# A transformer layer on 8 cores: the prologue of attention regrouped by chunks of 512 tokens

**Profile.** The page is one execution under the profiler, slowest core; times in us unless marked ns, Lnnn a source line. Parts: engine busy times, 40 slices in busy tenths (PEclk is TensorE's granted clock), DMA queues, the critical chain, the costliest instruction groups (busy, mean ns, idle before and its releaser), DMA issues.

```text
span 3209.3 us, 52366 instructions; the slowest of 8 cores (3186.5 to 3209.3 us)
## 1 busy us (share of the span) xinstructions
PE 2860.9 (89%) x15010; PEld 1181.3 (37%) x15010; DVE 1892.1 (59%) x3111; ACT 1223.1 (38%) x2062; POOL 650.0 (20%) x1060
## 2 busy tenths in 40 slices
PE   2689999999479999999805999999999999999997
PEld 0233333333123333333302444444444444444443
DVE  5377777776437777777603555555555455555562
ACT  1257777777226777777701111111111111111110
POOL 1333333331024555554200000000000000000000
PEclk9889999999779999999957999999999999999998
DMA  8444333332714444443355444444443333233321
GB/s 231 118 119 107 107 107 107 107 94 77 197 41 121 126 126 127 128 127 114 95 116 136 64 81 77 79 65 79 77 83 76 65 77 81 74 65 82 79 60 46
DMA packets 367568, 315.76 MB, mean 98 GB/s; under 512 B 213056, under 2 KB 318400, under 8 KB 366272
## 3 DMA queue, kind: packets, MB, share of 16 engines
q1 hardware_dynamic: 367296, 312.41, 40.1%
HBM read 212.99 MB, written 49.02 MB: 82 GB/s over the span
## 4 chain that ended last, share of the span: by engine, by line
PE 35%; DVE 8%; SPq 3%; issue 3%; DMA 1%; ACT 1%; DVEq 0%; ACTq 0%
PE psD L1192 14%; PE psU L1174 11%; PE psG L1174 7%; PE psO L1151 3%; DVE gup L1285 1%; DVE fst L1239 1%; DVE x L1235 1%; DVE fmv L1252 1%; SPq L1109 1%; DVE h L1248 1%; DVE h L1264 1%; SPq L1086 0%; SPq L1079 0%; DMA xqT<-xq 0%; DMA gqT<-gupq 0%
## 5 line engine op out<-in xcount | busy, mean ns | idle before, releaser
L870 DVE TENSOR_REDUCE nmx<-S 128x1 f32<-128x512 f32 (+3 forms) x1280 | 765.8, 609 | 275.7 <-PE S L737 156.8
L921 ACT ACTIVATE PT<-S 128x512 bf16<-128x512 f32 (+3 forms) x1280 | 665.2, 531 | 328.0 <-PE S L753 154.6
L1174 PE MATMUL psG<-w8g,xqT 128*128 128x512 fp8e4 x2048 | 464.6, 380 | 77.8 <-DMA xqT<-xq 66.1
L1225 ACT ACTIVATE gates<-psG,fg 128x1024 f32<-128x1024 f32 x128 | 142.6, 1114 | 928.4 <-PE psG L1174 928.0
L737 PE MATMUL S<-KT,QT 96*128 96x512 bf16 (+3 forms) x1280 | 460.0, 360 | 35.5 <-DVE nmx L870 27.2
L1174 PE MATMUL psU<-w8u,xqT 128*128 128x512 fp8e4 x2048 | 464.5, 380 | 15.8 <-DVE gup L1285 15.8
L1192 PE MATMUL psD<-w8d,gqT 128*128 128x512 fp8e4 x2048 | 449.6, 380 | 13.0 <-DMA gqT<-gupq 13.0
L753 PE MATMUL S<-QT,KT 128*128 128x512 bf16 (+3 forms) x1280 | 444.3, 347 | 12.9 <-ACT PT L921 11.2
L1285 DVE TENSOR_TENSOR gup<-psU,gates 128x1024 f32<-128x1024 f32 x128 | 156.5, 1223 | 460.8 <-PE psU L1174 460.8
L238 PE MATMUL S<-hT,wqb 128*128 128x512 bf16 x1024 | 370.7, 380 | 6.4 <-DVE qtmp L253 6.4
L1206 POOL TENSOR_TENSOR aT<-uT,rT 128x1024 bf16<-128x1024 f32 x32 | 77.8, 2430 | 1424.7 <-DMA rT<-r_scr 1424.7
(11 more groups left out here) (102 smaller groups left out, 2717.8 us busy)
## 6 DMA issues: line engine op xcount, KB each, us to landing
wr<-wgT SPq DMA_DIRECT2D x64, 512.0 KB, 4.5
wr<-wuT SPq DMA_DIRECT2D x64, 512.0 KB, 4.3
wr<-wdT SPq DMA_DIRECT2D x64, 512.0 KB, 4.0
xb<-x SPq DMA_DIRECT2D x32, 512.0 KB, 5.7
wq<-wqp SPq DMA_DIRECT2D x16, 1024.0 KB, 8.8
u_scr<-uS SPq DMA_DIRECT2D x64, 256.0 KB, 3.0
uT<-u_scr SPq DMA_DIRECT2D x32, 512.0 KB, 6.3
rT<-r_scr SPq DMA_DIRECT2D x64, 256.0 KB, 12.0
```

Source lines behind the costliest of these rows:

```text
L870: vector.tensor_reduce(out=nmx[U % 2][:, a:a + 1], in_=bank(n % 2, w), axis=AX.X, op=ALU.max, negate=True).then_inc(m_max, 1)
L921: scalar.activation(out=pt(p, Q, hd, j, off), in_=bank(2 + n % 2, 512, off), func=AF.Exp).then_inc(e_exp, 1)
L1174: mm = tensor.matmul(out=ps[:, 512 * n:512 * (n + 1)], lhsT=xqT[t % 2][:, 128 * k: 128 * k + 128], rhs=wsb[:, a:a + 512], start=(k == 0), ...
```

**Starting point.**

| what | us |
|---|---|
| median of 3 runs | 3225.18 (3223.22 to 3229.16) |
| the profiled execution: its time | 3210.87 |
| its span, slowest core (core 5) | 3209.3 |
| TensorE busy in it | 2860.9 (89%) |
| VectorE, ScalarE, GpSimd busy | 1892.1, 1223.1, 650.0 |
| first attention matmul, first sequence | 161.68 after the span's start |
| first attention matmul, second sequence | 951.81 |

**Reference program.**

```python
h = _layernorm(x)
q = concat([heads(h @ Wq), rope(heads(h @ Wqr))])      # 16 heads, 64 + 32
latent = h @ Wkvd                                      # 256
k = concat([heads(latent @ Wku), rope(h @ Wkr) for all heads])
v = heads(latent @ Wvu)
p = exp(causal(q k^T / sqrt(96)) - rowmax)
x = x + (p v / (sum(p) + exp(lobo_log))) @ Wo
h2 = act_quant(_layernorm(x))
x = x + act_quant(silu(h2 @ wg^T) * (h2 @ wu^T)) @ wd^T  # ternary weights
```

**Change tried.**

- K and Q of head pair 0 for a chunk are made within the chunk: Q of the first head ahead of V, K of the first head and Q of the second behind the second V tile, K of the second head at the end. ScalarE, VectorE and GpSimd follow that order. VectorE does the rotary key of a chunk and the Q products of it behind the statistics of tile 7, 11, 15, and at the end.
- ScalarE does seven square roots first and then one ahead of each V copy.
- Loads: four x tiles (four buffers) and wkvd first; wkr2, wq, wvu, wku and the tables between the transposes of tiles 0 to 2. In the second prologue wq follows the first four x tiles.
- Of the rotary table for K only rows 64 to 95 are loaded, the ones that are read (0.5 MB for 2 MB).
- Wo is loaded, cast and stored in 16 pieces of 128 x 512 within the attention of the first sequence (before: 8 pieces of 128 x 1024 in the first prologue).

```diff
@@ prologue, SyncE
-                for i in range(3):
+                for i in range(4):
                     load_x(i)
                 if s == 0:
-                    (wkvd, wvu, wku, wkr2, tabq, all here)
+                    load_w(0, "wkvd", w32[0])
-                sync.dma_start(out=tabk[:], in_=d["c_tabk"]).then_inc(
-                    a_w_in[5], 16)
-                load_wq(sync, P0)
                 if s == 1:
-                    sums_load(sync, 0)
+                    load_wq(sync, P0)
                 for i in range(NST):
                     I = NST * s + i
                     sync.wait_ge(a_h, I + 1)
-                    if i + 3 < NST:
-                        load_x(i + 3)
                     need(sync, a_hT[i % 2], 16 * (I // 2))
                     sync.dma_start_transpose(...)
+                    if i + 4 < NST:
+                        load_x(i + 4)
+                    if s == 0 and i == 0:
+                        load_w(1, "wkr2", wr32)
+                        load_wq(sync, P0)
+                    if s == 0 and i == 1:
+                        load_w(2, "wvu", w32[1])
+                        load_w(3, "wku", w32[2])
+                    if i == 2:
+                        sync.dma_start(
+                            out=tabk[64:96, :],
+                            in_=d["c_tabk"][64:96, :]).then_inc(a_w_in[5], 16)
+                        if s == 0:
+                            sync.dma_start(out=tabq[:], in_=d["c_tabq"])...
-                    (Wo: 8 loads at i = 6 to 13, 8 stores at i = 8 to 15)
@@ prologue, VectorE
                 for i in range(1, NST):
                     stats(i)
                     hidden(i - 1)
-                    if i in (8, 12):
-                        rope(i // 4 - 2)
+                    if i in (7, 11, 15):
+                        rope((i - 7) // 4)
+                        projected_q((i - 7) // 4)
                 hidden(NST - 1)
-                for c in (2, 3):
-                    rope(c)
-                for m in range(8):
-                    q_times_table(vector, S[:, 3584:4096], 8 * P0 + m, c)
+                rope(3)
+                projected_q(3)
@@ prologue, ScalarE
-                roots(0); roots(1); evict(0); roots(2); evict(1); ...
+                for i in range(7):
+                    root(i)
+                for c in range(4):
+                    (wait for the latent, copy it)
+                    for n in range(4):
+                        i = 4 * c + n
+                        if i + 7 < NST:
+                            root(i + 7)
+                        (wait for V of tile i, copy it)
+                        if n == 1:
+                            key(2 * c)
+                    key(2 * c + 1)
@@ prologue, TensorE, behind latent and rotary key of chunk c
+                    query(2 * c)
                     tensor.wait_ge(a_lat, g + 1)
                     for i in range(4 * c, 4 * c + 4):
                         (V of tile i: 4 matmuls)
-                (behind the chunks: K and Q for m = 0 to 7)
+                        if i % 4 == 1:
+                            key(2 * c)
+                            query(2 * c + 1)
+                    key(2 * c + 1)
@@ attention of the first sequence, SyncE and GpSimd
+                    if s == 0 and x < NMAIN and x % 40 == 10:
+                        (load a piece of Wo)
+                    if s == 0 and x < NMAIN and x % 40 == 22:
+                        (cast it on GpSimd)
+                    if s == 0 and x < NMAIN and x % 40 == 30:
+                        (store it to wo_scr)
```

More of the change, by code:

```diff
@@ L214, in build_program @@
     latT3 = latT[:].rearrange("p (k t) -> p k t", k=2)
-    a_x_in, a_st, a_std, a_h = (sems("a_x_in", 3), sem("a_stats"),
+    a_x_in, a_st, a_std, a_h = (sems("a_x_in", 4), sem("a_stats"),
                                 sem("a_std"), sem("a_h"))
@@ L219, in build_program @@
     a_w_in, a_w = sems("a_w_in", 6), sem("a_w_bf16")
-    a_wo_in, a_wo, a_wo_out = sems("a_wo_in", 2), sem("a_wo"), sems(
-        "a_wo_out", 2)
+    a_wo_in, a_wo, a_wo_out = sem("a_wo_in"), sem("a_wo"), sem("a_wo_out")
     a_tab, a_kr_out = sem("a_tab_in"), sem("a_kr_out")
@@ L286, in stage_prologue @@
         sc = ExitStack()
-        xb = [sb("xb%d_%d" % (s, b), [128, E], F32, sc) for b in range(3)]
+        xb = [sb("xb%d_%d" % (s, b), [128, E], F32, sc) for b in range(4)]
         hb = [sb("hb%d_%d" % (s, b), [128, E], BF16, sc) for b in range(2)]
         tabk = sb("tabk%d" % s, [128, 2 * T], F32, sc)
-        kra, krb = qtmp
+        kra = sb("kra%d" % s, [128, 512], F32, sc)
+        krb = sb("krb%d" % s, [128, 512], F32, sc)
         bst = sb("bst%d" % s, [128, 2 * 12], F32, sc)
@@ L297, in stage_prologue @@
             wr32 = sb("wr32", [128, 1024], F32, sc)
-            wo32 = [wr32, sb("wo32", [128, E], F32, sc)]
-            wob = [sb("wob_%d" % b, [128, E], BF16, sc) for b in range(2)]
         P0 = NPAIR * s
@@ L305, in load_x, with load_w @@
                     sync.dma_start(
-                        out=xb[i % 3][:],
+                        out=xb[i % 4][:],
                         in_=d["x"][s, 128 * i:128 * i + 128, :]).then_inc(
-                            a_x_in[i % 3], 16)
-                for i in range(3):
+                            a_x_in[i % 4], 16)
+                def load_w(b, name, buf):
+                    sync.dma_start(
+                        out=buf[:].rearrange("p (k n) -> p k n",
+                                             n=d[name].shape[1]),
+                        in_=d[name].rearrange("(k p) n -> p k n",
+                                              p=128)).then_inc(a_w_in[b], 16)
+                for i in range(4):
                     load_x(i)
                 if s == 0:
[L313 to L323, removed]
-                sync.dma_start(out=tabk[:], in_=d["c_tabk"]).then_inc(
-                    a_w_in[5], 16)
-                load_wq(sync, P0)
+                    load_w(0, "wkvd", w32[0])
                 if s == 1:
-                    sums_load(sync, 0)
+                    load_wq(sync, P0)
                 for i in range(NST):
@@ L337, in _ @@
                         in_=hb[i % 2][:]).then_inc(a_hT[i % 2], 16)
-                    if i == 4:
+                    if i + 4 < NST:
[7 more added lines that the diff above has]
+                    if i == 2:
+                        sync.dma_start(
+                            out=tabk[64:96, :],
+                            in_=d["c_tabk"][64:96, :]).then_inc(a_w_in[5], 16)
+                        if s == 0:
+                            sync.dma_start(out=tabq[:],
+                                           in_=d["c_tabq"]).then_inc(a_tab,
+                                                                     16)
+                    if i == 6:
                         sync.wait_ge(wq_bf, P0 + 1)
                         load_wq(sync, P0 + 1)
[L341 to L359, removed]
+                    if s == 1 and i == 8:
+                        sums_load(sync, 0)
+                if s == 1:
                     sums_store(sync, 0)
@@ L365, in _ @@
                     for b, (src, dst) in enumerate(
-                            ((w32[0], wkvd), (w32[1], wvu), (w32[2], wku),
-                             (wr32, wkr2))):
+                            ((w32[0], wkvd), (wr32, wkr2))):
                         gpsimd.wait_ge(a_w_in[b], 16)
@@ L370, in _ @@
                                            in_=src[:]).then_inc(a_w, 1)
[L371 to L374, removed]
+                gpsimd.wait_ge(wq_in, 16 * (P0 + 1))
+                gpsimd.tensor_copy(out=wqb[0][:], in_=wq32[:]).then_inc(
+                    wq_bf, 1)
                 if s == 0:
[L376 to L384, removed]
+                    for b, (src, dst) in enumerate(
+                            ((w32[1], wvu), (w32[2], wku))):
+                        gpsimd.wait_ge(a_w_in[b + 2], 16)
+                        gpsimd.tensor_copy(out=dst[:],
+                                           in_=src[:]).then_inc(a_w, 1)
+                    gpsimd.wait_ge(a_w, 4)
+                gpsimd.wait_ge(wq_bf, P0 + 1)
                 for m in range(8):
                     c, hd = divmod(m, 2)
+                    if m == 4:
+                        gpsimd.wait_ge(wq_in, 16 * (P0 + 2))
+                        gpsimd.tensor_copy(out=wqb[1][:],
+                                           in_=wq32[:]).then_inc(wq_bf, 1)
+                        gpsimd.wait_ge(wq_bf, P0 + 2)
                     q_evict(gpsimd, 8 * P0 + m, P0, hd, c)
@@ L392, in stats @@
                     I = NST * s + i
-                    vector.wait_ge(a_x_in[i % 3],
-                                   16 * ((6 if i % 3 == 0 else 5) * s
-                                         + i // 3 + 1))
+                    vector.wait_ge(a_x_in[i % 4],
+                                   16 * (4 * s + i // 4 + 1))
                     for f in range(2):
```

(92 more changed lines are left out.)

**After the run.** The kernel now needs 0.62% less time.

The changed kernel takes 3209.14 us (median of 20 runs) against 3225.64 us before (20 runs); the ratio is 0.9938, interval 0.9925 to 0.9950, which is 20.0 us of 3225.64.

What follows compares the result with a forecast made beforehand. Both prologues lie wholly on the path, with TensorE setting their end. Lengths 5 us less each, starts 1 and 9 us earlier, Wo 0: 5 + 1 + 5 + 9 = 20 us less, 3205 us, range 3188 to 3223.

Steps and rivals of the forecast that it cites:

- K and Q in the chunks: Both prologues, first latent matmul to first score: pair 0's K and Q fill TensorE's gaps, 100 us, 5 us less each.
- three times 24.5: First three chunks of a prologue: estimated at 24.5 us each, 8 us on top of 16.6.
- the last chunk with the close: End of a prologue: last chunk estimated at 21.5 us, then 5 us at the end.
- 5 us at the end: Behind a prologue's last chunk: 5 us estimated at the end, within the 100 us length.
- The knot: Prologue chunks: VectorE takes next tile's statistics only behind the chunk's second Q; ScalarE puts that tile's root before V copy.
- 8 us on top of a chunk's 16.6: First three chunks of a prologue: estimated 8 us more than the 16.6 us a chunk takes, 24.5 each.
- The first chunk at about 55 us: Start of the first prologue: first chunk expected at about 55 us, 1 us earlier.
- the idle queue: Start of the first prologue: the new load order leaves the DMA engines idle until tile 0 is normalised.
- The second prologue starting 9 us earlier: Start of the second prologue: 1.5 MB of table gone and x first, about 838 against 847.2 us, 9 us.
- Wo in attention at no cost: Attention: Wo costs GpSimd and the queue little on the path, 0 to 3 us, taken as 0.
- The strongest counter-case: Prologue chunks: 32 us each at TensorE's lower clock, 45 us lost, 3250 us; slower by over 0.2% given 0.08.
- The row that the forecast took as a sign of the lower clock: First prologue before the change: first latent group's 5.25 us against 3.62 us, cited for TensorE's lower clock in waits.

**Why the prediction was right, and where its terms were off.**

The main cause of the gain is that pair 0's K and Q moved from behind the fourth chunk into the chunks. A kernel with this alone, and the old loads, took 0.9933 of the time before (0.9908 to 0.9959), as the whole change did with 0.9938 (0.9925 to 0.9950); its two prologues together were 20.2 us shorter in the trace (301.3 to 281.1 us, mean of the cores), the whole change's 19.8 us. The forecast of 20 us less, 3205 us, met 20.0 us by the ratio and 3209.14 us as median. Its terms did not come out as they were set:

- K and Q in the chunks, 5 us less in each prologue: too small. From the first latent matmul to the first score the means fell from 105.3 to 94.3 and from 104.4 to 94.4 us, 11.0 and 10.0. On the profiled core, the first three chunks took 27.4, 25.7 and 20.7 us, 73.8 in all. The forecast's three times 24.5, 73.5, came near it by luck, as none of the three took 24.5. The step that failed is the last chunk with the close, taken as 21.5 and 5 us, which took 21.5 together: Q is emptied chunk by chunk, and TensorE waited 1.60 us before the first score instead of 5.52. In the second prologue it had waited only 1.32 us there before, so 5 us at the end had no ground in it.
- The knot was seen rightly: VectorE takes the next statistics behind the second Q of a chunk, and ScalarE a root ahead of the V copy. But it holds only the first two chunks; in the third a single root is left, ahead of the first V copy. The forecast put knot and moved work together at 8 us on top of a chunk's 16.6. In the first two chunks they cost 10.8 and 9.1: these took 27.4 and 25.7 us, and with VectorE and ScalarE reordered so that the knot is gone 20.0 and 19.4, so 7.4 and 6.3 of it went with the knot; both lengths fell to 77.8 and 78.8 us and the time to 3176.02 us, ratio 0.9848 (0.9793 to 0.9903).
- The first chunk at about 55 us, 1 us earlier: wrong in sign. It started at 62.0 us (mean) against 55.4, 6.6 later. The forecast named the idle queue and the loads ahead of the fourth transpose (5.0 MB of weights and tables and 1.5 MB of x, which it took together for weights and tables), and mis-sized what follows. On the profiled core the queue did nothing from 20 to 29 us and then worked for 32 us at 258 GB/s, some 8.3 MB, until the first chunk. At the 315 GB/s read from the kernel before, from 20 to 40 us, these would have been 26 us and the start 55 us (an estimate from these rows); the lower rate is that of a stretch with transposes in it, as in the kernel before from 29 to 56 us (core 7), at 234 GB/s. With the same loads ahead of the transposes, the queue busy from 20 to 29 us as well, the first chunk started at 52.0 us. The transposes also landed later between the loads (after 8.9 us in the median instead of 4.7); what this adds to the delay is not shown.
- The second prologue starting 9 us earlier: 5.4 (36.2 to 30.8 us). The direction held, the size was too large.
- Wo in attention at no cost: right. The first attention took 648.5 us before and after.

The sum, -11.0 + 6.6 - 10.0 - 5.4 = -19.8 us, met the forecast by luck: the two lengths fell by 11.0 us more than forecast, and the two starts together were 11.2 us worse. The forecast gave the starts half of the gain. They have none: later by 6.6 and earlier by 5.4 us, they come to 1.2 us lost.

The parts do not add up. The new loads with K and Q left behind took 0.9963 of the time before (0.9929 to 0.9997), 12.0 us less, and in its trace no later chunk of the first prologue waited for its tiles, where before two waited 0.98 and 6.36 us: on the four cores read there, the lengths are 95.9 and 99.6 us. With K and Q in the chunks the knot sets the length, 94.8 us with the old loads and 94.3 with the new ones in the first prologue, and tiles that come in time are worth nothing there. So the loads add nothing to a gain that K and Q make alone.

The strongest counter-case, chunks of 32 us at TensorE's lower clock, was half right: in the stretches behind the knot the granted clock was 0.52 and 0.55, nearly all at 1.2 GHz of 2.4, after V groups that had waited 3.73 and 4.01 us; but this made the first two chunks 27.4 and 25.7 us, not 32, and the other two took 20.7 and 21.5. The row that the forecast took as a sign of the lower clock, the first latent group's 5.25 us, does not show it: from 56 to 61 us the profile before has a granted clock of 1.00.

Open is why the kernel with the loads ahead of the transposes, 10.0 us earlier at its first chunk, gained only 11.3 us over before (ratio 0.9965, 0.9928 to 1.0002). In its trace the time went to the opening of the feed-forward part, from the end of the second attention to the first matmul with `w8d` (198.2 us against 188.3 after and 177.1 in the profiled execution before). No run isolates that.

**What to carry to other kernels.**

When work is moved into the gaps of a stage, look at what the engines that consume it do next in their lists: here VectorE's and ScalarE's wait for the moved work held up the tiles behind it, and reordering these two lists was worth more than the move itself (31.7 us of the two prologues against 19.8). Two cures for the same wait do not add up, so cost each with the other in place. Issue the large loads of a start while the queue would otherwise lie idle: with 9 us of idle queue filled, and no load left between the transposes, the first chunk came 10.0 us earlier, though this need not reach the kernel's time.

**What was not expected of the hardware.**

TensorE's clock turned a wait into more than its length. In the kernel after, V of one tile took 1.86 us behind the knot, with a granted clock of 0.52 there, and 1.03 us elsewhere; in the reordered kernel, with waits of about 1.25 us between V groups that K and Q half fill, the granted clock was 1.00 from 82 to 120 us, and the latent groups of the later chunks took 3.63 us where they took 4.73, 3.82 and 5.30. Waits of 1.25 us were not harmless everywhere: in the kernel before, with nothing between the V groups, two of the fourth chunk's took 1.86 us at a granted clock of 0.56 (core 5, 127 to 133 us).

```profile
127.75 1.86 PE L555 MATMUL S<-wvu_bf,latT 128*128 128x512 bf16 x4 [1.25 <-ACT V L501]
```

```profile
127.00:133.00 6.00, 4.00 (x9) 1.04 (x10) 0.00 (x0) 1.80 (x3) 0.00 (x0) 0.56 0.01 3
```

The opening of the feed-forward part, from the end of the second attention to its first matmul with `w8d`, took 177.1, 188.3, 185.0, 198.2 and 185.5 us (mean of the cores) in the profiled executions before, after, with K and Q alone in the chunks, with the loads ahead and with the two engines reordered, though no list of it was changed. In the same order the eight cores ended the second attention within 13.8, 7.4, 12.5, 6.3 and 9.9 us of each other: the closer together, the longer the opening. These are five executions, one of each kernel; that the cores hold each other up in their loads there is a guess which no run tests.
